# Attention and ternary feed-forward block on 8 cores: the first output projection inside the last attention steps, the first maxima inside the projections

## The edit

Four parts. (1) The first 24 events are taken as single-head ones and run inside the last projection chunk, in a PSUM buffer `early` of their own (it lies where `tp` was); the wait for the stores at the seam is moved to step 2 on ScalarE and step 8 on VectorE. (2) The event lead starts at the 10.5 units of those 24 events and grows by half a unit a step to 18. (3) The first output projection and its front work run in the last steps of attention; their inputs are loaded earlier. (4) Buffers are laid out anew so that none of this overlaps; absolute sums, ternary blocks and the down weights' sums are scheduled a little differently, and the mean of the gate and up weights is taken at an event rather than ahead of step 0. ScalarE also runs a one-column Exp and a one-column Silu ahead of their first real use.

```diff
+NEARLY = 24
 def abs_upto(slot):
-    return NABS * max(0, slot - 4) // 28
+    return min(NABS, NABS * max(0, slot - 4) // 26)
 def maxima_events():
...
+    for p in pcs[:NEARLY // 2]:
+        ev.append((p, 0, 1))
+        ev.append((p, 1, 1))
+    for t in range(NEARLY // 2, len(pcs), 3):
 def event_limits():
-    done, e, cost = 0.0, 0, 0.0
+    done, e = 0.0, NEARLY
+    cost = sum(width_of(p) for p, h, n in EVENTS[:e]) / 1024.0
+    cost0 = cost
     for x, (hp, u, i) in enumerate(STEPS):
-        goal = done + LEAD
+        goal = done + min(LEAD, cost0 + 0.5 * done)
...
-SUM_STEP = {3 + 5 * k: k for k in range(NSUM)}
+SUM_STEP = {7 + 5 * k: k for k in range(NSUM)}
...
+LAST_FILL = next(x for x in range(NX) if EVENT_UPTO[x] == NE)
+OUT_STEP = LAST_FILL + 5
+FRONT_STEP = OUT_STEP + 2
+MEAN_EVENT = [next(k for k in range(m, NE) if EVENTS[k][2] == 1)
+              for m in (NEARLY + 6, EVENT_UPTO[165])]
...
     # SyncE, chunk c, slice j
                 store_kq(c, j, False)
+                if c == NCH - 1:
+                    for k in range(6 * j, 6 * j + 6):
+                        if k in ENDS_AT:
+                            turn_maxima(ENDS_AT[k])
...
     # SyncE, step x
+            if x == LAST_FILL + 1:
+                tails = sum(1 for y in TAIL_STEP if y <= x)
+                e.wait_ge(d_cb, 16 * (7 + tails))
+                load_ctx(0)
+                load_ctx(1)
+                load_x1(0)
         store_tail(7)
-        e.wait_ge(d_cb, 16 * 15)
         e.wait_ge(g_w, 64)
         e.wait_ge(g_sg, 32)
-        load_tile(0)
-        load_tile(1)
+        e.wait_ge(t_qk, NX)
+        load_x1(1)
         for i in range(-1, 18):
             j, k = i + 1, i - 2
             if i + 3 < 16:
+                if i == -1:
+                    e.wait_ge(d_cb, 16 * 15)
                 e.wait_ge(t_o, j + 1)
                 e.wait_ge(v_x1, j + 1)
-                load_tile(i + 3)
+                load_ctx(i + 3)
+                load_x1(i + 3)
...
     # GpSimd
-        e.memset(mt[:], 0.0)
-        e.drain().then_inc(g_mt0, 1)
+        e.drain().then_inc(g_s1, 1)
...
-            if m < 64 and x * 64 >= m * NX:
+            if m < 64 and x * 64 >= m * (NX - 16):
                 ternary(m)
...
     # ScalarE
+        e.activation(warm[:], cc[:, 0:1], AF.Exp)
...
-        e.wait_ge(g_mt0, 1)
-        load_summed(0)
         for x in range(NX):
+            if x == 2:
+                e.wait_ge(g_s1, 1)
+                load_summed(0)
...
         evacuate(e, 63)
+        e.activation(warm[:], cc[:, 0:1], AF.Silu)
...
     # VectorE
+        c = NCH - 1
+        for j in range(4):
+            for k in range(6 * j, 6 * j + 4):
+                maximum(k)
+            rope(c, kq_index(c, j, False))
+            maximum(6 * j + 4)
+            maximum(6 * j + 5)
+        ev0 = NEARLY
         for x in range(NX):
+            if x == 8:
+                e.wait_ge(g_s1, 1)
...
+            if x == FRONT_STEP:
+                e.wait_ge(g_ctx, 7)
+                front1(0)
+                front2(0)
+            if x == FRONT_STEP + 4:
+                for n in range(64 - NM, 64):
+                    e.wait_ge(d_fold[n % NF], 16 * (n // NF + 1))
+                front3(0)
         normalize_tail(7)
...
-        front1(0)
-        front2(0)
-        front3(0)
...
     # TensorE
+        c = NCH - 1
+        e.wait_ge(s_xt, 32)
+        for j in range(4):
+            k = kq_index(c, j, False)
+            fill_maxima(6 * j)
+            fill_maxima(6 * j + 1)
+            e.wait_ge(v_kq, k - 1)
+            half_kq(c, j, False, 0)
+            fill_maxima(6 * j + 2)
+            fill_maxima(6 * j + 3)
+            half_kq(c, j, False, 1)
+            half_v(c, j, 0)
+            fill_maxima(6 * j + 4)
+            fill_maxima(6 * j + 5)
+            half_v(c, j, 1)
+        e.wait_ge(v_kq, NKQ)
+        e.wait_ge(s_v, 64)
+        ev0 = NEARLY
         for x in range(NX):
...
                 weigh(x - 3)
                 weigh(x - 2)
+                if x - 1 == OUT_STEP // 2 * 2:
+                    e.wait_ge(d_wo, 16)
+                    e.wait_ge(v_mx, NE)
+                    out_proj(0, (0,))
+                if x - 3 == OUT_STEP // 2 * 2:
+                    out_proj(0, (1,))
         weigh(NX - 2)
         weigh(NX - 1)
-        out_proj(0)
+        out_proj(1)
         e.wait_ge(g_w, 64)
         e.wait_ge(g_sg, 32)
+        e.wait_ge(s_ev, 64)
         for ti in range(16):
-            if ti < 15:
+            if 0 < ti < 15:
                 out_proj(ti + 1)
             gate_up(ti)
```

More of the change, by code:

```diff
@@ L82, in maxima_events @@
     pcs = maxima_pieces()
-    for t in range(0, len(pcs), 3):
+    for p in pcs[:NEARLY // 2]:
+        ev.append((p, 0, 1))
+        ev.append((p, 1, 1))
+    for t in range(NEARLY // 2, len(pcs), 3):
         p, q, r = pcs[t:t + 3]
@@ L140 @@
              for u in range(7)}
-SUM_STEP = {3 + 5 * k: k for k in range(NSUM)}
-SUM_LOAD = {5 + 5 * k: k + 1 for k in range(NSUM)}
+SUM_STEP = {7 + 5 * k: k for k in range(NSUM)}
+SUM_LOAD = {9 + 5 * k: k + 1 for k in range(NSUM)}
 SIGN_LOW = {182 + 12 * k: k for k in range(32)}
@@ L175, in build_nc @@
     vp = esP.enter_context(nc.psum_tensor("vp", [128, 1024], F32))
-    tp = esP.enter_context(nc.psum_tensor("tp", [128, 2048], BF16))
+    esT = ExitStack()
+    tp = esT.enter_context(nc.psum_tensor("tp", [128, 2048], BF16))
+    esT.close()
+    early = esP.enter_context(nc.psum_tensor("early", [128, 1024], F32))
     esP.close()
@@ L199, in build_nc @@
     cc = sbuf(es, "cc", [128, 4], F32)
+    pm = sbuf(es, "pm", [128, 2 * 32], F32)
+    bs1, bs2 = pm[:, 0:12], pm[:, 12:24]
+    mv1, mv2 = pm[:, 24:26], pm[:, 26:28]
+    rs1, rs2 = pm[:, 28:30], pm[:, 30:32]
+    qs, sgu = pm[:, 32:40], pm[:, 40:44]
+    warm = sbuf(es, "warm", [128, 1], F32)
     esK = ExitStack()
@@ L209, in build_nc @@
           sbuf(esK, "qS1", [128, 2048], BF16)]
+    fold = sbuf(esK, "fold", [128, NF * 256], BF16)
+    mt = sbuf(esK, "mt", [128, (NM + 1) * 128], F32)
     esW = ExitStack()
@@ L219, in build_nc @@
     dn = sbuf(esM, "dn", [128, 64], F32)
-    fold = sbuf(esM, "fold", [128, NF * 256], BF16)
-    mt = sbuf(esM, "mt", [128, (NM + 1) * 128], F32)
-    pm = sbuf(esM, "pm", [128, 2 * 32], F32)
     wst = sbuf(esM, "wst", [128, 2 * 1024], F32)
@@ L228, in build_nc @@
     esM = ExitStack()
+    hq = sbuf(esM, "hq", [128, 4096], BF16)
     ctxS = sbuf(esM, "ctxS", [128, 2 * 1024], BF16)
+    xqT = sbuf(esM, "xqT", [128, 2 * 1024], BF16)
     zb = sbuf(esM, "zb", [128, 1024], F32)
-    xq = sbuf(esM, "xq_s", [128, 1024], BF16)
-    xqT = sbuf(esM, "xqT", [128, 2 * 1024], BF16)
-    sgb = sbuf(esM, "sgb", [128, 2 * 512], F32)
+    x1b = sbuf(esM, "x1b", [128, 4 * 1024], F32)
     hbuf = sbuf(esM, "hbuf", [128, 4096], F32)
-    hq = sbuf(esM, "hq", [128, 4096], BF16)
     outb = sbuf(esM, "outb", [128, 2 * 1024], F32)
-    x1b = sbuf(esM, "x1b", [128, 4 * 1024], F32)
-    bs1 = sbuf(esM, "bs1", [128, 12], F32)
-    bs2 = sbuf(esM, "bs2", [128, 12], F32)
     bs3 = sbuf(esM, "bs3", [128, 12], F32)
-    mv1 = sbuf(esM, "mv1", [128, 2], F32)
-    mv2 = sbuf(esM, "mv2", [128, 2], F32)
     mv3 = sbuf(esM, "mv3", [128, 2], F32)
-    rs1 = sbuf(esM, "rs1", [128, 2], F32)
-    rs2 = sbuf(esM, "rs2", [128, 2], F32)
     rs3 = sbuf(esM, "rs3", [128, 3], F32)
-    qs = sbuf(esM, "qs", [128, 8], F32)
-    sgu = sbuf(esM, "sgu", [128, 4], F32)
     hs = sbuf(esM, "hs", [128, 8], F32)
@@ L260, in build_nc @@
     tab = sbuf(esA, "tab", [128, 2 * 1536], F32)
+    rt = sbuf(esA, "rt", [128, 2 * 2048], F32)
+    vst = sbuf(esA, "vst", [128, 2 * 4096], BF16)
     pos = sbuf(esA, "pos_s", [128, 161], F32)
     frq = sbuf(esA, "frq", [128, 2], F32)
-    ang = sbuf(esA, "ang", [128, 320], F32)
-    red = sbuf(esA, "red", [128, 640], F32)
-    qi = sbuf(esA, "qi", [128, 320], I32)
     trg = sbuf(esA, "trg", [128, 320], F32)
@@ L270, in build_nc @@
     rs = sbuf(esA, "rs", [128, 12], F32)
-    rt = sbuf(esA, "rt", [128, 2 * 2048], F32)
+    esT = ExitStack()
+    ang = sbuf(esT, "ang", [128, 320], F32)
+    red = sbuf(esT, "red", [128, 640], F32)
+    qi = sbuf(esT, "qi", [128, 320], I32)
+    esT.close()
     ro = sbuf(esA, "ro", [128, 4 * 1024], BF16)
-    vst = sbuf(esA, "vst", [128, 2 * 4096], BF16)
+    wqS = sbuf(esA, "wqS", [128, 8 * 1024], BF16)
+    wkS = sbuf(esA, "wkS", [128, 8 * 1024], BF16)
+    wvS = sbuf(esA, "wvS", [128, 8 * 1024], BF16)
     wab = sbuf(esA, "wab", [128, 2 * 2048], F32)
@@ L280, in build_nc @@
     xr = sbuf(esL, "xr", [128, 2 * 1024], F32)
+    sgb = sbuf(esL, "sgb", [128, 2 * 512], F32)
+    xq = sbuf(esL, "xq_s", [128, 1024], BF16)
     esL.close()
@@ L312, in build_nc @@
     g_ro = sem("g_ro")
-    g_mt0 = sem("g_mt0")
+    g_s1 = sem("g_s1")
     g_w = sem("g_w")
@@ L425, in store_v, with turn_maxima @@
             ).then_inc(d_vs[c % 2], 16)
+        def turn_maxima(n):
+            e.wait_ge(v_nm, n + 1)
+            if n >= NF:
```

(185 more changed lines are left out.)

16 lines of the change are left out of this document (removed).

## The program it belongs to

```python
def reference(x, wqkv, wo, w_gate, w_up, w_down):
    # x (4, 4096, 1024) f32, 16 heads of 64, INNER 4096
    a = layernorm(x) @ wqkv                 # q, k, v; q and k rotated (RoPE)
    p = softmax(q @ k.T / 8 + causal)       # causal, 4096 x 4096 per head
    x = x + layernorm((p @ v) @ wo)
    h = act_quant(layernorm(x))             # 127 / max|row|, round
    g = silu(h @ wq(w_gate).T)              # wq: ternary weights,
    u = h @ wq(w_up).T                      #   threshold from mean|w|
    return x + layernorm(act_quant(g * u) @ wq(w_down).T)
```

## Where the time went without the edit

| what | value |
|---|---|
| time, median of 3 runs | 2109.1 us (2103.92 to 2110.22) |
| profiled execution, its own time | 2100.06 us |
| span of its slowest core | 2098.5 us |
| TensorE busy (matmul) | 1855.4 us, 88% |
| VectorE / ScalarE / GpSimd busy | 1405.8 / 998.8 / 839.9 us |
| VectorE maximum over two heads, mean | 1142 ns |
| VectorE maximum over one head, mean | 682 ns |
| TensorE busy in 340 to 360, 360 to 380, 380 to 400 us | 16.46, 10.41, 13.15 us of 20 |
| TensorE busy in 1280 to 1300, 1300 to 1320, 1320 to 1340 us | 17.58, 8.28, 11.54 us of 20 |
| VectorE busy in the same three | 3.88, 3.68, 8.15 us of 20 |
| granted TensorE clock in 360 to 380 and 380 to 400 us | 0.50, 0.50 |
| granted TensorE clock in 1300 to 1320 and 1320 to 1340 us | 0.74, 0.66 |

### Its profile

The page is one execution under the profiler, slowest core; times in us unless marked ns, Lnnn a source line. Parts: engine busy times, 40 slices in busy tenths (PEclk is TensorE's granted clock), DMA queues, the critical chain, the costliest instruction groups (busy, mean ns, idle before and its releaser), DMA issues.

```text
span 2098.5 us, 43480 instructions; the slowest of 8 cores (2081.9 to 2098.5 us)
## 1 busy us (share of the span) xinstructions
PE 1855.4 (88%) x15364; PEld 1000.3 (48%) x15364; DVE 1405.8 (67%) x1991; ACT 998.8 (48%) x1156; POOL 839.9 (40%) x614
## 2 busy tenths in 40 slices
PE   4889998788998999988899966799999999999997
PEld 2334443355555666655566644244444444444443
DVE  6657774787787888877788874455566655555553
ACT  3155564376776787777777755122222222212221
POOL 4435543674575777787767584000000000000000
PEclk9899999699999999999999988799999999999999
DMA  8489887544444252525252521232222222222111
GB/s 265 156 251 283 268 228 206 147 124 150 125 133 141 70 155 69 156 78 146 76 148 79 121 72 39 60 61 51 51 59 57 55 61 51 62 60 51 36 36 50
DMA packets 186522, 235.38 MB, mean 112 GB/s; under 512 B 127294, under 2 KB 149438, under 8 KB 177982
## 3 DMA queue, kind: packets, MB, share of 16 engines
q1 hardware_dynamic: 162236, 129.83, 22.7%
q10 hardware_dynamic: 13824, 67.12, 10.3%
q0 software_dynamic: 10256, 35.66, 6.4%
HBM read 175.70 MB, written 33.78 MB: 100 GB/s over the span
## 4 chain that ended last, share of the span: by engine, by line
PE 57%; DVE 12%; DVEq 9%; DMA 7%; issue 7%; ACT 4%; ACTq 2%; POOLq 1%; POOL 1%; SPq 1%
PE lp L1535 12%; PE dp L1549 11%; PE kqp L1301 6%; PE mp L1389 6%; DVE pm L1085 6%; PE ob L1476 4%; PE vp L1315 4%; PE st L1430 4%; PE st L1441 3%; PE ob L1485 3%; PE cp L1520 3%; ACT pT L888 2%; DVEq L1180 2%; DMA wsg<-wdt 2%; DVEq L1154 1%
## 5 line engine op out<-in xcount | busy, mean ns | idle before, releaser
L888 ACT ACTIVATE pT<-st 128x1024 bf16<-128x1024 f32 x512 | 504.7, 1022 | 216.8 <-PE st L1441 163.6
L1085 DVE TENSOR_REDUCE pm<-mp 128x2 f32<-128x1024 f32 (+2 forms) x384 | 438.4, 1142 | 101.0 <-PE mp L1389 62.2
L1389 PE MATMUL mp<-kS,qS 64*128 64x512 bf16 (+3 forms) x1280 | 307.4, 359 | 75.8 <-DVE pm L1085 62.8
L916 ACT ACTIVATE sgb<-lp,sgu 128x512 f32<-128x512 f32 x128 | 87.9, 687 | 477.6 <-PE lp L1535 474.8
L1090 DVE TENSOR_REDUCE pm<-mp 128x1 f32<-128x512 f32 (+1 forms) x384 | 261.8, 682 | 74.0 <-PE mp L1389 36.3
L1430 PE MATMUL st<-fold,steps_s 64*128 64x512 bf16 (+1 forms) x1152 | 247.1, 372 | 45.7 <-ACT pT L888 28.4
L1535 PE MATMUL lp<-wgS,xqT 128*128 128x512 fp8e4 x1024 | 244.7, 382 | 36.7 <-DVE hbuf L1221 30.1
L735 POOL TENSOR_SCALAR rs<-mv 128x1 f32<-128x1 f32 x32 | 6.9, 217 | 641.8 <-DVE mv L1155 641.8
L1221 DVE SCALAR_TENSOR_TENSOR hbuf<-lp,sgu,sgb 128x512 f32<-128x512 f32 x128 | 95.7, 749 | 249.8 <-PE lp L1535 249.5
L1441 PE MATMUL st<-qS,kS 64*128 64x256 bf16 (+1 forms) x2304 | 246.1, 267 | 0.3 <-issue 0.3
L1535 PE MATMUL lp<-wuS,xqT 128*128 128x512 fp8e4 x1024 | 243.8, 381 | 0.0
(11 more groups left out here) (141 smaller groups left out, 2599.4 us busy)
## 6 DMA issues: line engine op xcount, KB each, us to landing
wsg<-wdt ACTq DMA_DIRECT2D x64, 512.0 KB, 4.0
xin<-x SPq DMA_DIRECT2D x32, 512.0 KB, 9.2
wab<-wgt ACTq DMA_DIRECT2D x16, 1024.0 KB, 8.7
wab<-wut ACTq DMA_DIRECT2D x16, 1024.0 KB, 7.3
wst<-wgt POOLq DMA_DIRECT2D x32, 512.0 KB, 4.5
wst<-wut POOLq DMA_DIRECT2D x32, 512.0 KB, 4.5
kt<-ro SPq DMA_DIRECT2D x32, 256.0 KB, 6.1
vt<-vst SPq DMA_DIRECT2D x8, 1024.0 KB, 7.2
```

What stands on the lines that cost most here:

```text
L888: e.activation(pT[:, pb:pb + 1024], st[:, pa:pa + 1024], AF.Exp, scale=0.125).then_inc(s_exp, 1)
L1085: e.reduce_max(bass.AP(pm, po, [[64, 128], [8, 2]]), bass.AP(mp, 0, [[1536, 128], [512, 2], [1, wid]]), axis=AX).then_inc(v_mx, 1)
L1389: i = e.matmul(mp[:, o:o + w], qS[b][lo:hi, s * 128:(s + 1) * 128], kS[b][lo:hi, ko:ko + w], start=(hf == 0 or half == 1), stop=(not tail) ...
```

## Measured

Change in run time: +0.38%.

The changed kernel takes 2112.6 us (median of 20 runs) beside 2110.5 us for the kernel before on the same chips; the ratio is 1.0038 with a 95% interval of 1.0024 to 1.0051. It is slower by 0.4%, where 1.7% faster was forecast. Some executions of any kernel here fall into a slower state (9 of 20 before, 1 of 20 after); medians in this text are of all executions, ratios of the fast ones alone. The page of the profiled execution (its own time 2125.97 us, 0.6% above the median) opens with the span and the busy times, and its fourth part gives the chain that ended last.

A forecast was written before the change was run, and what follows sets the result against it. The prediction took two seams between stages to set time that no steady work fills: 22 (first seam) + 17 (second) + 2 (table loads) - 6 (GpSimd) = 35 us; 2109 - 35 = 2074 us, range 2055 to 2097.

The forecast's parts named there:

- GpSimd's tighter work: Ternary blocks packed tighter during attention: the normalization at 1219.87 has one or two more blocks ahead, 6 us given back.
- The strongest way to the other side: GpSimd late at every head pair, fold transposes stalled 6 us over seven pairs, early maxima stalling projections: 2118 us; slower 0.04.
- The first seam: Projections to attention: step 2's exponential near 370 us instead of 398, 28 us earlier, 6 back, net 22 us.
- the maxima's lead grows: Early attention: lead grows from 10.5 units to 18 by 1.14 us VectorE reductions, partly hidden by slack; 6 us back.
- The second seam: Attention to feed-forward: tile 0's front work overlaps the last steps, xqT lands about 1317 instead of 1333.6; net 17 us.
- 3 allowed: Last unit's steps: the 16 matmuls of tile 0's front work cost them about 3 us.
- The 2 us for table loads: Listed with the second seam: a table load or two saved, 2 us.
- The head start that GpSimd lost: GpSimd at the start of attention: its first wait for reciprocals, 42.6 us, covers the lost head start.

## Looking back

### Why the prediction was wrong

**Main cause.** During attention GpSimd makes the gate and up weights ternary in 64 blocks, each of two comparisons and a subtraction. The change spreads these blocks over 560 steps of attention in place of 576. That makes the kernel 1.0% slower and eats all that is gained at the two seams, where the projections end and where attention ends. With only this placing undone the changed kernel takes 0.9935 of the time before (2085.9 us beside 2102.5); with only this placing put into the kernel before, it takes 1.0109 of it. The steps from 216 to 560 take 539.8 us before, 567.3 after, 538.7 with the placing undone.

**Why so little moves so much.** GpSimd is busy for 40% of the span and yet nearly full during attention. Beside the blocks it has, every 12 steps, an addition for the down weights: ScalarE writes signs into the one buffer `sgn` (a sign pass) and GpSimd adds them to the weights; and once per pair of heads it normalizes the context. By the trace a block takes about 10.8 us (two comparisons of 2.84, a subtraction of 2.13, a DMA issue of 0.6, and 2.4 of gaps), an addition 2.0 and a normalization 4.5. A head pair of 72 steps holds 8 blocks, 6 additions and one normalization: 86 + 12 + 5 = 103 us, and it lasts 107 us. At 560 steps it holds 72 / 8.75 = 8.2 blocks, 106 us.

That sum still fits; what the tighter placing does beyond it is to move blocks against their neighbours. Two blocks and an addition take 24 us, and 12 steps take 18, so two such gaps close together leave GpSimd behind. And at the fourth pair of heads the block that had filled GpSimd's wait for the reciprocals now stands behind that wait: GpSimd idles 8.4 us there (mean of the cores), 6.9 with the placing alone, and not at all before or with the placing undone. How much of the cost belongs to the bunching and how much to the order was not tried apart. In both cases ScalarE, which has one buffer for the signs, waits for GpSimd ahead of an exponential: 26 to 37 us per core in all, where the kernel before has 2 to 7. The largest of these waits, 11.0 us (4.0 before), falls where GpSimd also stands idle some 10 us behind its load of the output weights. With two buffers for the signs, and the tighter placing kept, these waits vanish, 17 of the 28.6 us between steps 216 and 560 return and the time is 0.9988 of that before; the lag then reaches TensorE by another route, a late normalization (19.4 us behind its step at the fifth pair, 6.7 with the placing undone) and the transposes of maxima that are queued behind its store on SyncE.

**The step that failed most.** The prediction took 6 us for GpSimd's tighter work, at a single place, a normalization near 1220 us that holds back a transpose. The direction was right, but the size was 29 us and the route another: the sum left out ScalarE's waits for GpSimd's additions, which can come with every sign pass, 12 steps apart from step 187 on. The trace before already showed the thin margin. ScalarE's waits at its two tightest additions (27 and 29) came to 2 to 7 us per core, and elsewhere its closest sign pass began 0.1 to 3.0 us behind the end of the addition, depending on the core. The strongest way to the other side did name GpSimd falling behind at every pair of heads, but by way of late normalizations and the transposes behind them, and all chances for a slower kernel came to 0.04. That its 2118 us lies near the measured 2112.6 is luck: it also counted on early maxima that cost more than they gain, and the seams gained.

**The first seam: 22 us forecast, 8 to 10 measured.** The prediction had step 2's exponential 28 us earlier and gave 6 us back while the maxima's lead grows. Step 2 came 20.6 us earlier. The last projection ends 11.5 us later, not 7 (3.6 us of that are there before the last chunk begins: the first V matmul of chunk 6 starts at 295.0 us for 291.4; in other kernels of this case with the same code up to there it starts at 291.7 to 294.0), and the store of vst is issued 12.5 us later, not 4. From step 2 to step 16 the changed kernel then takes 32.4 us for 21.5: the fourth unit's transpose takes 10.8 to 15.7 us to land behind 2.5 MB of keys, queries and values, which used to load under the first maxima. With that load issued later, on top of the placing undone, this stretch takes 27.9 us, close to the 6 us allowed, and step 16 comes 6 us earlier; but ScalarE then waits for its weights, step 24 gains only 1.3 us and the time nothing measurable.

**What held, and what is missing.** The second seam: from the last exponential to the first gate matmul 14.0 us in place of 31.5, with xqT's transpose behind the last tail's store as forecast, and 3.3 us more in the last 15 steps (3 allowed): 14.2 us gained for the 17 forecast. The 2 us for table loads were taken apart from this; on core 6 the two loads, 1.28 us each, stand at 25.5 and 1320.5 us after, where they stood at 394.6 and 1337.4, and what that is worth by itself was not tried. The head start that GpSimd lost (first block done at 400 us for 390) was indeed covered by its first wait for reciprocals. With the placing undone all of it together gives 17 us by the mean of the cores' spans and 0.65% of the time, where the prediction's sum, without the 6 us for GpSimd, comes to 41. Half of what is missing is the first seam's. Another 4 us are lost between steps 144 and 168 (44.5 us for 40.6, and 44.8 with the whole change); the diff moves the last sum of the down weights from step 158 to 162, just there, but whether that is the cause was not tried.

By the Trainium skill, "GPSIMD Engine Reference", section 3.1, a `tensor_tensor` add of f32 over 2048 elements takes 4497 ns on GpSimd. The trace has nearly the same for a multiply of two f32 inputs that writes bf16: the context's normalization, 128x2048, takes 4.52 us.

By the Trainium skill, "Trainium Kernel Development and Optimization", Key Constraints, DMAs issued from SyncE, ScalarE and GpSimd run on the same 16 DMA engines and interleave. The trace fits it: with the 2.5 MB issued from SyncE later, weight loads issued from ScalarE are waited for, 3.9 us between steps 16 and 24 (mean of the cores), where none was before.

### What to carry to other kernels

Before moving an engine's work closer together, count what stands in its program between two semaphores that another engine waits for, and compare it with the time of that gap, not with the engine's share of the span. A block of work that stands just ahead of a wait fills it; moved one place, behind the wait, it leaves the engine idle and late, though no gap holds more work than before. A single handoff buffer in the in-order program of the pacing engine turns a helper's shortest gap into a stall; a second one helps only until the lag finds the next wait. And a wait that one removes at a seam may have been the time in which a large load ran.

### What the runs showed of the hardware

A DMA transpose of one unit's maxima lands in 2.3 us at best and in 10.8 to 15.7 us on the eight cores of the changed kernel where it stands behind a 2.5 MB load issued ahead of it from the same queue; with that load issued later it lands in 2.3 to 2.9 us. While the load runs, in 380 to 400 us, the DMA engines of core 6 are busy for 0.91 of the time. GpSimd's f32 comparison of 128x1024 to bf16 takes 2.84 us, while VectorE's subtraction of a constant over 128x1024, also f32 to bf16, takes 0.69 us:

```profile
L710 POOL TENSOR_SCALAR wpn<-wst,wthr 128x1024 bf16<-128x1024 f32 x64 | 182.1, 2845 | 84.1 <-issue 72.3 <-DMA wst<-wgt 11.7
...
L1299 DVE TENSOR_SCALAR hq<-hbuf 128x1024 bf16<-128x1024 f32 x64 | 44.4, 694 | 43.0 <-ACT hbuf L953 42.9
```

The rows are from the groups by shape of core 6 after (busy us, mean ns of one, idle before). The two operations differ by a factor of four at the same shapes and types; no run here has the comparison on VectorE, so what moving it would gain is not shown.
